# A graph kernel's third pass: gathered chunks multiplied eight dense batches later

## The chip, the cores and the metric

The kernel runs on one core of a Trainium2 chip. Five engines of that core matter: TensorE (PE in the profile; PEld is its weight load), VectorE (DVE), ScalarE (ACT), GpSimd (POOL) and SyncE (SP). Each engine works through its own instructions in the order in which they are written, and the engines meet at semaphores only. The metric is the device time of one execution in microseconds (us). Before the change, three executions took 1948.52, 1948.9 and 1953.03 us; the median is 1948.9 us.

## The reference, cut to what matters

Two graph layers follow one another on a graph of 3125 nodes with 128 features and 103125 edges, sorted by their target node. The stage touched here is the end of the first layer, its last three lines:

```python
h = jnp.maximum(_layernorm(x, axis=-1), 0.0)
# in _L0_gnn_ref(h, edge_weight1, W1, b1, W2, b2, src, dst):
h = _graph_conv(feat, W1, b1, src, dst, out_norm, in_norm, n)   # first pass over the edges
h = jax.nn.relu(h)
h = _graph_conv(h, W2, b2, src, dst, out_norm, in_norm, n)      # second pass
msg = h[src] * eweight                                          # third pass
return jax.ops.segment_sum(msg, dst, num_segments=n)
...
x = x + (the result above)
# then layernorm, relu and the second layer (16 relations, a time term), which is not touched
```

So the third pass computes, for every node, the sum over its incoming edges of an edge weight times the row of `h` at the edge's source.

## The kernel before, in words

The 3125 nodes are padded to 3200 (25 tiles of 128). The targets are cut into 8 groups of 400 nodes. The third pass (`q == 2`) does the sum in two ways at the same time:

- **Dense, groups 0 to 5.** A weighted adjacency matrix is built and then multiplied with `H`. One group is 20 batches, so there are 120 dense batches in all. For a batch, DVE writes one-hot matrices (`onehots_weighted`: five tensor_tensor instructions on lines 866, 868 and 871), PE multiplies them (`build`, 30 matmuls on line 1444), and ACT copies the bank to the matrix (`take`, line 1240). The matrix of a group is multiplied with the 25 tiles of `H` while the next group is built (`apply`, line 1474). The last dense group, number 5, has no next group to hide behind. It is multiplied in four parts (`apply_part`, line 1487): ten matmuls in each of its batches 6 to 19, and 60 more behind its last batch.
- **Gathered, groups 6 and 7.** The edges of the last 800 targets are 196 chunks of 128 edges (VN = 196). POOL gathers the 128 source rows of a chunk from DRAM with one indirect DMA (line 557) into a ring of 20 slots. DVE writes the chunk's weighted one-hot for 16 targets, for 7 chunks in one step (`gathered_onehots`, lines 950 and 953). PE multiplies row and one-hot into banks 6 and 7 (`gathered`, lines 1540 and 1547). ACT empties those banks (`take_gathered`).

What sets the order is a fixed order written out on each engine. PE does, in one batch: build, apply (or apply_part), then the gathered chunks that belong to that batch. A step is 4 batches and 7 chunks, so there are 1.75 chunks to a batch. PE waits for a chunk's rows at the first chunk of every five only (`v_landed`, one semaphore for each five slots of the ring), and POOL may fill a slot when PE has used it (`v_used`). A wait for rows stops everything that stands behind it on PE, the next build too. DVE, which may be two batches ahead of PE and no more, then stops as well.

The gathers read `h` from DRAM, which SP writes from `H` when the second pass is over (line 441). PE's first gathered chunk therefore stands right behind the time of that write.

Names used below: VT = 7 (chunks of a step), DSTEPS = 30 (steps of 4 dense batches), RJ = 5 (chunks under one landing semaphore), VRING = 20 (slots). Batch b of the text is group b // 20, batch b % 20 of it, both from 0. Chunks are counted from 0.

Of the kernel before, what the change touches and what calls it, by code (L numbers as in the profile page):

```python
# [37 lines left out]
def gnn_kernel(nc, x, src, dst, etype, eweight, eweight1, W1, b1, W2, b2, basis, comp, root, bias, tp_w, tp_b,  # L38
# [28 lines left out]
    GB = NBATCH // NG  # L67
# [14 lines left out]
    RSLOTS = NT * BLC  # L82
# [20 lines left out]
    V0 = VD // P * BLC + min(n for n in range(BLC) if RANGE[n] + RD > VD % P)  # L103
    VN = (NT - 1) * BLC + LASTC - V0
    VB = VD // P
    VRING = 20
    DSTEPS = ND * GB // 4
    VT = -(-VN // DSTEPS)
    assert V0 + DSTEPS * VT <= RSLOTS and VN >= (DSTEPS - 2) * VT
    VBASE = [(V0 + n) // BLC * P + RANGE[(V0 + n) % BLC] - VD for n in range(VN)]  # L110
    VLAST = [max(n for n in range(VN) if VBASE[n] // GD <= k) for k in range(NG - ND)]
    VFIRST = [min(n for n in range(VN) if (VBASE[n] + RD - 1) // GD >= k) for k in range(NG - ND)]
# [19 lines left out]
    with ExitStack() as ctx:  # L132
# [170 lines left out]
        v_ring = h3_words[:, 0:VRING * F].rearrange("p (n f) -> p n f", f=F)  # L303
        v_oh, v_eq = (h3_words[:, VRING * F + a * RD * VT:VRING * F + b * RD * VT] for a, b in ((0, 2), (2, 3)))
        v_oh = v_oh.rearrange("p (a d j) -> p a d j", a=2, j=VT)
        v_eq = v_eq.rearrange("p (d j) -> p d j", j=VT)
        v_end = VRING * F + 3 * RD * VT + 2 * VRING
        v_ix = h3_words[:, v_end - 2 * VRING:v_end].bitcast(I32)
# [303 lines left out]
        def _(dve):  # L612
# [248 lines left out]
            def onehots_weighted(b, k):  # L861

                c0 = b * (4 * BW) + k * BW
                dve.wait_ge(s_built, b * 4 + (NBATCH + 4 + k - 1))
                dve.wait_ge(s_oh, b * 4 + (NBATCH + k - 1))
                v.tensor_tensor(w_eq[:, k % 2], iotas(P, BW // 2, 1, WC), pairs(keyB[:, ds(c0, BW)], WC),
                                ALU.is_equal).then_inc(s_weq, 1)
                v.tensor_tensor(w_lo[:, k % 2], iotas(P, BW // 2, 0, P), pairs(loB[:, ds(c0, BW)], P), ALU.is_equal)
                dve.wait_ge(s_weq, b * 4 + (k + 1))
                for part in range(3):  # L870
                    last = v.tensor_tensor(w_dh[:, k % 2, part], w_eq[:, k % 2],  # L871
                                           pairs(w_part[:, part, ds(c0, BW)], WC), ALU.mult)
                last.then_inc(s_oh, 1)
# [60 lines left out]
            def fast_weighted_onehots():  # L934
                dve.wait_ge(s_built, NBATCH + 4)
                dve.wait_ge(s_wr, 1)
                dve.wait_ge(s_pdv, 2 * NT)
                rest = ew1C[:, 0:WN]
                for k in range(2):
                    v.tensor_copy(w_part[:, k, :], rest).then_inc(s_wpart, 1)  # L940
                    dve.wait_ge(s_wpart, 2 * k + 1)
                    v.tensor_tensor(rest, rest, w_part[:, k, :], ALU.subtract).then_inc(s_wpart, 1)
                    dve.wait_ge(s_wpart, 2 * k + 2)
                v.tensor_copy(w_part[:, 2, :], rest).then_inc(v_ready, 1)
                dve.wait_ge(v_ready, 1)

                def gathered_onehots(b, half):

                    dve.wait_ge(v_used, b * VT + (VRING - VT))
                    v.tensor_tensor(v_eq, iota_f[:, 0:RD].unsqueeze(2).to_broadcast([P, RD, VT]), colR[:, ds(b * VT + V0, VT), 1].unsqueeze(1).to_broadcast(  # L950
                        [P, RD, VT]), ALU.is_equal).then_inc(v_eqs, 1)
                    dve.wait_ge(v_eqs, b + 1)
                    v.tensor_tensor(v_oh[:, half], v_eq, ew1R[:, ds(b * VT + (V0 - VB * BLC), VT)].unsqueeze(
                        1).to_broadcast([P, RD, VT]), ALU.mult).then_inc(v_ohs, 1)

                def step(b, half):
                    gathered_onehots(b, half)
                    for k in range(4):
                        onehots_weighted(b, k)

                with dve.Fori(0, DSTEPS // 2) as i:
                    for half in range(2):
                        step(i * 2 + half, half)
                if DSTEPS % 2:
                    step(DSTEPS - 1, 0)

            for q in range(3):
                with dve.If(fast == 1):
# [199 lines left out]
        def _(act):  # L1168
# [19 lines left out]
            for to in (keyB, loB, ew1C):  # L1188
                for t0 in range(0, WT, 4):
                    n = min(4, WT - t0)  # L1190
# [78 lines left out]
            for q in range(3):  # L1269
                with act.If(fast == 1):  # L1270
                    groups = ND if q == 2 else NG
                    for g in range(groups):
                        for j in range(GB // 4):
                            if q != 1:
                                take(q, g, j)

                            for k in range(NG - ND - 1):
                                if q == 2 and g * (GB // 4) + j == VLAST[k] // VT + 1:
                                    take_gathered(k)
                        if g > 0:  # L1280
                            take_agg(q, g - 1)
                    take_agg(q, groups - 1)
                    if q == 2:
                        take_gathered(NG - ND - 1)
                with act.Else():
                    if q == 0:
                        act.wait_ge(g_sq, 1)
                        a.activation(sc2, sc2, ACT.Sqrt).then_inc(g_sq, 1)
                        act.wait_ge(g_rows, 80)
                        a.activation(g_ew, g_ew, ACT.Exp, bias=tw[0:EP, 6:7], scale=tw[0:EP, 5:6]).then_inc(g_ready, 1)  # L1290
                    general_take(q, q).then_inc(s_agg, ND if q == 2 else NG)
                    if q == 2:
                        act.sem_inc(v_agg, NG - ND)
                if q == 0:
                    for t in range(NT):
                        act.wait_ge(s_pdv, t + 1)
                        last = a.activation(H[:, t, :], H[:, t, :], ACT.Relu, scale=onorm[:, t:t + 1])
                        if t % TP == TP - 1:
                            last.then_inc(s_h, 1)
# [67 lines left out]
        def _(pe):  # L1367
# [184 lines left out]
            for q in range(3):  # L1552
                with pe.If(fast == 1):
                    groups = ND if q == 2 else NG
                    for g in range(groups + 1):
                        for i in range(GB):
                            if g < groups and q != 1:
                                build(q, g, i)

                            part, piece_ = divmod(i - 6, 5)  # L1560
                            if q == 2 and g == ND - 1 and 0 <= part:
                                for hi in range(piece_ * TP, (piece_ + 1) * TP):
                                    apply_part(part, hi)
                            if q == 2 and g == ND and i == 0:
                                for part, first in ((2, 4 * TP), (3, 0)):
                                    for hi in range(first, NT):
                                        apply_part(part, hi)

                            if g > 0 and not (q == 2 and g == ND):
                                for hi in range(NT * max(i - 1, 0) // (GB - 1), NT * i // (GB - 1)):  # L1570
                                    apply(q, g - 1, hi)
                            if q == 2:
                                batch = g * GB + i
                                for n in range(VT * batch // 4, min(VT * (batch + 1) // 4, VN)):
                                    gathered(n)
                with pe.Else():
                    general_pass(q, q)
                pe.wait_ge(s_agg, q * NG + (ND if q == 2 else NG))
                if q == 2:
                    pe.wait_ge(v_agg, NG - ND)  # L1580
                for t in range(NT):
                    if q * NT + t >= 2:
                        pe.wait_ge(s_pdv, q * NT + t - 1)
                    tile = aggT[:, t * P:(t + 1) * P]
                    if q < 2:
                        mm = t_.matmul(bank[6 + t % 2][:, 0:F], tile, (W1s, W2s)[q], start=True, stop=True)
                    else:
                        mm = t_.transpose(bank[6 + t % 2][:, 0:F], tile, ident)
                    mm.then_inc(s_pmm, 1)
# [126 lines left out]
```

## Time and profile before

| what | value |
|---|---|
| profiled execution, device time | 1949.09 us |
| its span, first to last instruction | 1947.3 us |
| median of three executions | 1948.9 us |
| mean granted TensorE clock | 0.833 of full speed |
| PE busy in the span | 1520.6 us (78%) |
| DVE busy | 1200.2 us (62%) |
| POOL busy | 1147.1 us (59%) |
| ACT busy | 354.4 us (18%) |
| third pass, first one-hot to last group-5 matmul | about 503 us to 828.5 us of the span |

The chain that ended last belongs by 29% to POOL, 28% to PE, 17% to DVE, 15% to issue and 7% to DMA. These shares are averages over stages with different limits; the stage of this change is one sixth of the span. "Issue" is time in which an engine waited for nothing that the profile shows; POOL's short gap ahead of every gather is of that kind.

### The profile page before, as it was taken

Reading aid. Unit: us, or ns where it says so; the run is one execution under the profiler, and the core shown is the slowest. Engines: PE = TensorE matmul, PEld = TensorE weight load, DVE = VectorE, ACT = ScalarE, POOL = GpSimd, SP = SyncE. Lnnn points to the kernel's source line nnn. Section 1 sums busy time; section 2 is a strip of 40 time slices with the busy share of each in tenths; the row PEclk is TensorE's granted clock in tenths of the full one; section 3 lists DMA queues with packets and bytes.
Section 4 is the critical chain, followed back from the end, with each engine's and each line's share of the span. In section 5 each row is a group of like instructions: output and inputs, shape, how many; then the busy total and the mean of one; then the engine's idle time right before and its main releaser. Section 6 shows DMA issues by size and latency. Waiting matters only on the chain.

```text
span 1947.3 us, 42943 instructions
## 1 busy us (share of the span) xinstructions
PE 1520.6 (78%) x16187; PEld 1121.5 (58%) x16187; DVE 1200.2 (62%) x3771; ACT 354.4 (18%) x820; POOL 1147.1 (59%) x1099
## 2 busy tenths in 40 slices
PE   3635999499588888948887887888788878887886
PEld 3633665255476766825665665566556656665664
DVE  7869996900789898563465555455554545465554
ACT  7053554000122222130000000000000010000000
POOL 1503003930477777027777777777777777777772
PEclk9976999799669998956787887787877887787887
DMA  4301300040211111023223222222223222222231
GB/s 115 86 11 54 133 28 15 0 181 31 62 47 48 46 50 47 9 63 79 80 80 81 78 80 78 80 79 79 79 81 79 79 79 79 80 80 81 79 80 35
DMA packets 65418, 133.03 MB, mean 68 GB/s; under 512 B 19891, under 2 KB 45478, under 8 KB 64055
## 3 DMA queue, kind: packets, MB, share of 16 engines
q0 software_dynamic: 47280, 99.19, 19.0%
q1 hardware_dynamic: 18052, 32.56, 5.0%
q8 instruction: 70, 1.15, 0.2%
q14 instruction: 16, 0.13, 0.0%
HBM read 114.44 MB, written 17.24 MB: 68 GB/s over the span
## 4 chain that ended last, share of the span: by engine, by line
POOL 29%; PE 28%; DVE 17%; issue 15%; DMA 7%; ACT 4%; DVEq 1%; POOLq 0%; SPq 0%; ACTq 0%
POOL arena L581 21%; PE bank L1628 8%; POOL H L557 7%; PE bank L1470 6%; DMA arena<-table_scratch,arena 4%; DVE oh_words L857 4%; DVE arena L1069 3%; PE bank L1648 3%; PE bank L1631 2%; ACT oh_words L1175 2%; PE bank L1474 2%; PE bank L1633 2%; PE bank L1444 1%; DVE H L384 1%; DMA H<-table_scratch,H 1%
## 5 line engine op out<-in xcount | busy, mean ns | idle before, releaser
L581 POOL DMA_INDIRECT arena<-table_scratch,arena x831 | 796.3, 958 | 267.3 <-issue 246.9
L1628 PE MATMUL bank<-arena 128*128 128x256 bf16 (+15 forms) x3369 | 595.6, 284 | 43.3 <-DMA arena<-table_scratch,arena 43.0
L1631 PE MATMUL bank<-arena 128*128 128x48 bf16 x2493 | 510.1, 226 | 0.0
L1628 PEld LDWEIGHTS bank<-arena 128*128 128x128 bf16 x3369 | 315.7, 111 | 127.7 <-DMA arena<-table_scratch,arena 55.1
L1044 DVE TENSOR_TENSOR arena<-arena 128x80 bf16<-128x80 bf16 (+1 forms) x342 | 86.3, 294 | 373.8 <-PE bank L1633 373.7
L1631 PEld LDWEIGHTS bank<-arena 128*128 128x128 bf16 x2493 | 279.2, 112 | 1.5
L1470 PE MATMUL bank<-arena,H 128*128 128x400 bf16 x1200 | 237.3, 344 | 26.6 <-DVE H L384 26.6
L557 POOL DMA_INDIRECT H<-table_scratch,H x196 | 211.0, 1077 | 64.8 <-issue 53.3
L1328 ACT COPY arena<-bank 128x512 f32<-128x512 f32 x98 | 59.0, 602 | 880.0 <-PE bank L1633 880.0
L1048 DVE TENSOR_SCALAR arena<-iota_h,arena 128x256 bf16<-128x256 int16 x831 | 180.7, 295 | 0.0
L1470 PEld LDWEIGHTS bank<-arena,H 128*128 128x128 bf16 x1200 | 110.3, 100 | 102.2 <-issue 20.5
L1633 PE MATMUL bank<-arena 128*16 128x16 bf16 x831 | 157.2, 189 | 0.0
L1633 PEld LDWEIGHTS bank<-arena 128*16 128x16 bf16 x831 | 79.7, 96 | 131.7 <-issue 106.2
L1069 DVE SCALAR_TENSOR_TENSOR arena<-bank,arena 128x128 f32<-128x128 f32 x400 | 140.8, 352 | 14.2
L1616 PE MATMUL bank<-clear,zerob 128*128 128x512 bf16 x98 | 49.0, 500 | 112.3 <-DVE arena L1051 112.3
L1444 PE MATMUL bank<-oh_words 128*128 128x50 bf16 x3600 | 123.6, 192 | 12.0 <-DVE oh_words L871 11.9
L1444 PEld LDWEIGHTS bank<-oh_words 128*128 128x128 bf16 x3600 | 122.8, 104 | 15.6 <-DVE oh_words L871 12.8
L871 DVE TENSOR_TENSOR oh_words<-w_eq,H 128x500 bf16<-128x500 bf16 x360 | 128.3, 410 | 0.0
L857 DVE TENSOR_TENSOR oh_words<-iota,loB 128x2560 bf16<-128x2560 bf16 x80 | 118.8, 1485 | 2.5 <-ACTq L1225 1.8
L1240 ACT COPY arena<-bank 128x500 f32<-128x500 f32 x120 | 69.0, 575 | 259.4 <-PE bank L1444 247.3
L1474 PE MATMUL bank<-arena,H 128*128 128x400 f32 x250 | 112.5, 553 | 0.0
L1547 PEld LDWEIGHTS bank<-H 128*128 128x128 f32 x400 | 69.1, 217 | 75.2 <-DMA H<-table_scratch,H 44.4
(251 smaller groups left out, 1829.7 us busy)
## 6 DMA issues: line engine op xcount, KB each, us to landing
arena<-table_scratch,arena POOLq DMA_INDIRECT x831
spill_scratch<-arena SPq DMA_DIRECT2D x4, 2500.0 KB, 7.8
arena<-spill_scratch SPq DMA_DIRECT2D x4, 2500.0 KB, 8.7
H<-table_scratch,H POOLq DMA_INDIRECT x196
table_scratch<-H SPq DMA_DIRECT2D x5, 480.0 KB, 3.4
table_scratch<-H SPq DMA_DIRECT2D x1, 1600.0 KB, 7.1
out_dram<-arena SPq DMA_DIRECT2D x24, 64.0 KB
edge_scratch<-arena SPq DMA_DIRECT2D x1, 1160.2 KB
```

Of the source, the lines that this page charges most:

```text
L557: g.indirect_dma_start(v_ring[:, n, :], None, table_dram, bass.IndirectOffsetOnAxis(ap=v_ix[:, half * VRING + n:half * VRING + n + 1], axi ...
L581: g.indirect_dma_start(ring[:, n, :], None, table3, bass.IndirectOffsetOnAxis(ap=idxs[:, n:n + 1], axis=0)).then_inc(landed[n // RJ], 16)
L857: v.tensor_tensor(oh_lo_b[:, half], iotas(P, HB // 2, 0, P), pairs(loB[:, ds(c0, HB)], P), ALU.is_equal)
L871: last = v.tensor_tensor(w_dh[:, k % 2, part], w_eq[:, k % 2], pairs(w_part[:, part, ds(c0, BW)], WC), ALU.mult)
L1048: v.tensor_scalar(oh_seg[:, to, j, :], iota_h, now[:, n + j, 0:1], None, ALU.is_equal)
L1069: v.scalar_tensor_tensor(fin[:, r % 2, :], bank[4 + r // 4][:, (r % 4) * F:(r % 4 + 1) * F], inv[:, 1, r:r + 1], fin[:, (r + 1) % 2, :], A ...
L1444: mm = t_.matmul(to, w_lo[:, i % 2, w // 2, :, w % 2], w_dh[:, i % 2, part, w // 2, :, w % 2], start=(part == 0), stop=(part == 2))
L1470: mm = t_.matmul(to, H3[:, hi, k * F:(k + 1) * F], block, start=(hi == 0 and k == 0), stop=(hi == NT - 1 and k == 2))
L1474: mm = t_.matmul(to, H[:, hi, :], block, start=(hi == 0), stop=(hi == NT - 1))
L1628: t_.matmul(bank[q % 2][:, (a0 - q * QD) * R:(a1 - q * QD) * R], row, seg[:, (a0 - d0) * R:(a1 - d0) * R], start=False, stop=False, skip_g ...
L1631: t_.matmul(bank[2][:, 0:3 * P].rearrange("p (k d) -> p k d", d=P)[:, :, d0:d0 + RD], row, tim, start=False, stop=False, skip_group_check= ...
L1633: t_.matmul(bank[2][0:R, 3 * P + d0:3 * P + d0 + RD], typ, rel, start=False, stop=False, skip_group_check=True).then_inc(s_used, 1)
```

## The change

The gathered chunks get a lag of two steps (VLAG = 2), that is eight dense batches. PE multiplies chunk n in the batch that stands eight later than before; DVE writes the gathered one-hots of step s ahead of dense step s + 2 instead of dense step s; ACT empties the first gathered bank two steps later. The number of gathered steps falls from 30 to 28, and 28 steps of 7 are just the 196 chunks. Dense batches keep their order. The order and number of POOL's gathers and of all of SP's transfers is as it was.

```diff
@@ -105,8 +105,10 @@
     DSTEPS = ND * GB // 4
-    VT = -(-VN // DSTEPS)
-    assert V0 + DSTEPS * VT <= RSLOTS and VN >= (DSTEPS - 2) * VT
+    VLAG = 2
+    VSTEPS = DSTEPS - VLAG
+    VT = -(-VN // VSTEPS)
+    assert V0 + VSTEPS * VT <= RSLOTS and VN >= (VSTEPS - 2) * VT
@@ -953,16 +955,17 @@
-                def step(b, half):
-                    gathered_onehots(b, half)
+                def dense_step(b):
                     for k in range(4):
                         onehots_weighted(b, k)
 
-                with dve.Fori(0, DSTEPS // 2) as i:
+                for b in range(VLAG):
+                    dense_step(b)
+                with dve.Fori(0, VSTEPS // 2) as i:
                     for half in range(2):
-                        step(i * 2 + half, half)
-                if DSTEPS % 2:
-                    step(DSTEPS - 1, 0)
+                        gathered_onehots(i * 2 + half, half)
+                        dense_step(i * 2 + (half + VLAG))
+                assert VSTEPS % 2 == 0
@@ -1275,7 +1278,7 @@
-                                if q == 2 and g * (GB // 4) + j == VLAST[k] // VT + 1:
+                                if q == 2 and g * (GB // 4) + j == VLAST[k] // VT + 1 + VLAG:
                                     take_gathered(k)
@@ -1570,8 +1573,8 @@
                             if q == 2:
-                                batch = g * GB + i
-                                for n in range(VT * batch // 4, min(VT * (batch + 1) // 4, VN)):
+                                batch = g * GB + i - 4 * VLAG
+                                for n in range(max(VT * batch // 4, 0), min(VT * (batch + 1) // 4, VN)):
                                     gathered(n)
```

PE at the start of the third pass, before. L1444 is the build of one batch (banks 0 to 3 in turn), L1547 the gathered chunks of that batch (rows from the ring, which lies in the memory of `H3`):

```order
L1444 MATMUL bank0<-oh_words 128x50 x30
L1540 MATMUL bank6<-clear,zerob 128x400
L1547 MATMUL bank6<-H3 128x3
L1444 MATMUL bank1<-oh_words 128x50 x30
L1547 MATMUL bank6<-H3 128x7
L1547 MATMUL bank6<-H3 128x10
L1444 MATMUL bank2<-oh_words 128x50 x30
```

The same place in the changed kernel (its lines are 3 higher). The builds of batches 0 to 8 are written one behind the other; the last six of the nine are shown:

```order
L1447 MATMUL bank3<-oh_words 128x50 x30
L1447 MATMUL bank0<-oh_words 128x50 x30
L1447 MATMUL bank1<-oh_words 128x50 x30
L1447 MATMUL bank2<-oh_words 128x50 x30
L1447 MATMUL bank3<-oh_words 128x50 x30
L1447 MATMUL bank0<-oh_words 128x50 x30
L1543 MATMUL bank6<-clear,zerob 128x400
L1550 MATMUL bank6<-H3 128x3
L1447 MATMUL bank1<-oh_words 128x50 x30
L1550 MATMUL bank6<-H3 128x7
```

The first gathered chunk moved from behind the first build to behind the ninth.

PE near the end of the third pass, before: batch 111 (the last one with gathered chunks) and the two behind it. L1487 is a part of group 5, L1474 the apply of group 4:

```order
L1444 MATMUL bank3<-oh_words 128x50 x30
L1487 MATMUL bank5<-arena,H 128x100 x5
L1474 MATMUL bank4<-arena,H 128x400
L1547 MATMUL bank7<-H3 128x16 x2
L1444 MATMUL bank0<-oh_words 128x50 x30
L1487 MATMUL bank5<-arena,H 128x100 x5
L1474 MATMUL bank4<-arena,H 128x400
L1444 MATMUL bank1<-oh_words 128x50 x30
```

The end of the third pass in the changed kernel: batches 118 and 119 and the 60 matmuls of the last two parts (in this list one entry is two matmuls of the trace):

```order
L1447 MATMUL bank2<-oh_words 128x50 x30
L1490 MATMUL bank5<-arena,H 128x100 x5
L1477 MATMUL bank4<-arena,H 128x400
L1550 MATMUL bank7<-H3 128x16 x2
L1447 MATMUL bank3<-oh_words 128x50 x30
L1490 MATMUL bank5<-arena,H 128x100 x5
L1477 MATMUL bank4<-arena,H 128x400 x2
L1550 MATMUL bank7<-H3 128x16 x2
L1490 MATMUL bank5<-arena,H 128x100 x30
```

Batches 112 to 119, which held no gathered chunk before, now hold the last 14.

## Rows read from the trace of the kernel before

**Rows 1.** Windows view: busy time (instructions) in five stretches of the third pass.

```profile
core 0: us, PE busy (x) PEld busy (x) DVE busy (x) ACT busy (x) POOL busy (x), PEclk, DMA share, GB/s
506.00:520.00 14.00, 7.39 (x126) 6.96 (x127) 7.71 (x20) 1.73 (x3) 10.81 (x11) 0.50 0.18 46
520.00:580.00 60.00, 48.85 (x796) 44.29 (x794) 52.79 (x130) 13.81 (x24) 46.18 (x45) 0.64 0.19 47
660.00:760.00 100.00, 87.53 (x1484) 69.66 (x1484) 89.56 (x221) 24.71 (x44) 76.91 (x74) 0.97 0.19 49
760.00:779.40 19.40, 15.55 (x220) 12.19 (x219) 15.09 (x38) 4.20 (x8) 14.89 (x15) 0.82 0.17 45
779.40:821.70 42.30, 42.30 (x623) 36.12 (x623) 28.69 (x70) 8.05 (x14) 4.24 (x4) 1.00 0.04 10
```

**Rows 2.** Waits view, PE, 500 to 830 us: total, times, longest.

```profile
PE bank L1547 <- DMA H<-table_scratch,H: 42.0, 28, 6.3
```

**Rows 3.** Groups of instructions, third pass: POOL's gathers; busy, mean ns, idle before.

```profile
L557 POOL DMA_INDIRECT H<-table_scratch,H x196 | 211.0, 1077 | 64.8 <-issue 53.3 <-PE bank L1547 6.6 <-POOL H L550 4.9
```

**Rows 4.** Timeline of POOL: start, duration, instruction, idle time before it.

```profile
506.14 1.19 POOL L557 DMA_INDIRECT H<-table_scratch,H  x1 [0.85 <-POOL H L550]
510.51 0.94 POOL L557 DMA_INDIRECT H<-table_scratch,H  x1 [0.30 <-issue]
515.50 0.94 POOL L557 DMA_INDIRECT H<-table_scratch,H  x1 [0.30 <-issue]
...
528.95 0.98 POOL L557 DMA_INDIRECT H<-table_scratch,H  x1 [0.30 <-issue]
...
540.88 1.01 POOL L557 DMA_INDIRECT H<-table_scratch,H  x1 [0.31 <-issue]
...
753.60 1.09 POOL L557 DMA_INDIRECT H<-table_scratch,H  x1 [0.30 <-issue]
...
760.59 1.09 POOL L557 DMA_INDIRECT H<-table_scratch,H  x1 [0.31 <-issue]
...
768.78 1.30 POOL L557 DMA_INDIRECT H<-table_scratch,H  x1 [0.31 <-issue]
...
783.74 1.09 POOL L557 DMA_INDIRECT H<-table_scratch,H  x1 [0.30 <-issue]
```

**Rows 5.** Timeline of PE, same columns.

```profile
514.38 0.58 PE L1547 MATMUL bank<-H 128*128 128x3 f32 x2 [6.33 <-DMA H<-table_scratch,H]
...
763.50 0.37 PE L1547 MATMUL bank<-H 128*128 128x16 f32 x2 [1.30 <-DMA H<-table_scratch,H]
...
771.72 1.04 PE L1547 MATMUL bank<-H 128*128 128x16 f32 x4 [2.55 <-DMA H<-table_scratch,H]
772.60 1.41 PE L1444 MATMUL bank<-oh_words 128*128 128x50 bf16 x30
...
776.93 1.41 PE L1444 MATMUL bank<-oh_words 128*128 128x50 bf16 x30
...
779.41 0.93 PE L1444 MATMUL bank<-oh_words 128*128 128x50 bf16 x30
...
788.88 0.92 PE L1444 MATMUL bank<-oh_words 128*128 128x50 bf16 x30
...
791.88 0.92 PE L1444 MATMUL bank<-oh_words 128*128 128x50 bf16 x30
...
804.50 0.93 PE L1444 MATMUL bank<-oh_words 128*128 128x50 bf16 x30
...
807.14 0.93 PE L1444 MATMUL bank<-oh_words 128*128 128x50 bf16 x30
...
821.69 6.84 PE L1487 MATMUL bank<-arena,H 128*128 128x100 f32 x60
```

**Rows 6.** Timeline of DVE, same columns.

```profile
503.25 0.37 DVE L950 TENSOR_TENSOR H<-iota_f,colR 128x112 f32<-128x112 f32 x1 [0.39 <-DVE H L944]
...
516.47 0.42 DVE L866 TENSOR_TENSOR w_eq<-iota,keyB 128x500 bf16<-128x500 bf16 x1 [6.10 <-PE bank L1444]
...
528.74 0.36 DVE L950 TENSOR_TENSOR H<-iota_f,colR 128x112 f32<-128x112 f32 x1
...
537.78 0.35 DVE L950 TENSOR_TENSOR H<-iota_f,colR 128x112 f32<-128x112 f32 x1
```

## The prediction

> **What bounds the kernel now.** I read the windows view first, cut at the borders of the third pass. From 660 to 760 us, where the pass runs evenly, PE is busy 87.5 us of 100, DVE 89.6 and POOL 76.9 [rows 1]. None looks full. But POOL's busy time leaves out the 0.30 us that stand ahead of every gather whether anything is late or not [rows 4]: 74 x 0.30 = 22.2 us, and 76.9 + 22.2 = 99.1. So POOL is the engine without slack. Its 196 gathers were idle for 64.8 us in all, and 53.3 of that is this fixed gap ("issue"); the 6.6 us put down to PE are such gaps of 0.30 too, or stand beside an index copy [rows 3]. The first gather starts at 506.14, the last at 783.74: 277.6 / 195 = 1.42 us from one to the next.
>
> The waits view names the other side: PE stood 42.0 us, 28 times, before gathered matmuls, for rows that had not landed [rows 2]. Three such waits are shown: 6.33 us at 514.38, and the last two, that end at 763.50 and 771.72 [rows 5]. Landing takes 2.9 us from the start of the last gather of a five: 760.59 to 763.50, 768.78 to 771.72 [rows 4, 5].
>
> So in one step (4 dense batches, 7 chunks) POOL needs 7 x 1.42 = 9.96 us; DVE needs 9.04 (from one gathered one-hot at 528.74 to the next at 537.78, without a wait) [rows 6]; PE needs 87.5 / (100 / 9.96) = 8.7 [rows 1]. POOL sets the pace of the dense work as well, because build and gathered chunks stand in one queue on PE. From batch 106 on it is different: each batch has its ten matmuls of group 5 more, PE is busy 42.30 of 42.30 us [rows 1], and the gathers are ahead. This tail (batches 106 to 119) sets the end of the pass. Everything behind it, the normalisation, the table and the third stage, hangs on it in a line, so a shift of the end of the pass is a shift of the end of the kernel.
>
> **The change part by part.**
>
> *PE's order, the main term.* POOL's list of gathers is untouched and already runs without pause, so chunk n lands when it did, up to small slips. What moves is the dense batch that has to wait for it. Before, the last wait was that of chunk 180, in batch 103; two batches later the tail began, at 779.41 [rows 5]. After, batch b waits for the chunk that batch b - 8 waited for. The last five that is needed ahead of batch 106 opens with chunk 170, in batch 105 (7 x 97 / 4 = 169.75). Its last gather, chunk 174, started at 753.60 [rows 4]; the rows are there at 753.60 + 2.91 = 756.5, and with chunk 170's matmuls (0.2) batch 106 starts at 756.7. Can PE and DVE be there so early? DVE starts its first dense batch at 503.25 instead of behind the gathered one-hot [rows 6]; 105 batches are 26.25 steps, at 9.04 that is 237.3, so 740.6, and some 3 us for PE behind it: 743.5, before 756.5. PE needs less than DVE. So it still waits there, and POOL sets the start of the tail: 779.41 - 756.7 = 22.7 us earlier.
>
> *POOL's pace under a busier DVE.* While DVE waited, gathers came every 1.25 us (510.51 to 515.50, four of them); while it worked without pause, every 1.49 (528.95 to 540.88, eight, with one index copy among them) [rows 4]. The change takes DVE's early waits away: the one of 6.10 us [rows 6], and in all 14.0 - 7.7 = 6.3 us up to 520 and 60.0 - 52.8 = 7.2 us from 520 to 580 [rows 1]. In those 13.5 us POOL made 13.5 / 1.25 = 10.8 gathers, each of which would now take 0.17 (to the mean) or 0.24 us more: 1.8 to 2.6. I take 2.0. The bounds: 0, if the pace does not depend on DVE, and 175 x (1.49 - 1.42) = 12 us, if all the gathers up to chunk 174 ran as in the busy stretch. Nearest is the small end, since from 580 us on DVE waits in both kernels for the same reason. The Trainium skill, "SBUF — State Buffer", section "Who interferes with whom", says that DVE and GpSimd share one pair of ports, that tensor_tensor has no mode that holds both, and infers that it takes only the read side while descriptors for gathers need the write side. All of DVE's instructions in the loop are tensor_tensor, so by that rule the slip is 0 and the gain 2 us more; the 1.25 against 1.49 us in the rows speaks for a small slip, and I keep the rows' value.
>
> *The clock behind the last wait.* After the wait that ends at 771.72, the builds of batches 104 and 105 took 1.41 us instead of 0.93: TensorE had fallen to its lower level (mean 0.82 from 760 to 779.4, against 1.00 behind it) [rows 1, 5]. The two batches took 779.41 - 772.60 = 6.8 us, where 2 x 8.7 / 4 = 4.4 is usual. These 2.4 us are in the 22.7. After a last wait at 756.5 the fall may come again or not (most of the 28 waits had none: the mean is 0.97 from 660 to 760). I take half: 1.2 us less gain, bounds 0 and 2.4.
>
> *The tail becomes longer.* Batches 112 to 119 now hold 14 chunks that they did not. A batch with two chunks took 791.88 - 788.88 = 3.00 us, one of the same kind without took 807.14 - 804.50 = 2.64 [rows 5]: 0.18 a chunk, 14 x 0.18 = 2.5 us, in full on the path since PE never idles there. The rows do not stop it again: in the tail PE takes a chunk every 3.2 / 1.75 = 1.8 us, POOL makes one in 1.42, and the last gather (783.74, landed about 789 with the slip) is needed in batch 119, at about 759.9 + 13 x 3.2 = 801.
>
> *What costs nothing.* The two DVE steps that go (28 for 30) stood in the tail, where DVE is busy 28.7 of 42.3 us [rows 1]. ACT empties bank 6 two steps later, in a place where PE has used its last chunk already; that bank is not needed again in the pass, and ACT is busy 8.1 us of those 42.3. DVE's wait for the other half of the one-hot buffer moves along with PE's gathered chunks, so it stays as long satisfied as before; behind it stands the next dense step, which PE would wait for within two batches. DVE's list gets eight dense batches written out ahead of its loop, which adds no work. If the cover of any of these failed it would show as one wait of 1 to 2 us, not repeated.
>
> *The sum*, against the profiled execution of 1949.09 us (0.2 over the median of 1948.9): 22.7 - 2.0 - 1.2 = 19.5 us at the start of the tail, less 2.5 in it: 17.0 us. 1949.1 - 17.0 = 1932.1, so 1932. The first wait of 6.33 us and most waits up to about 600 us disappear; then PE has caught up with POOL (it gains 9.96 - 9.04 = 0.9 us a step on a lead of about 7.5) and waits as it did. The gain is not the 42 us of waits, it is the 14 chunks of lead at 1.42 = 20 us, less what is lost at the end.
>
> **The rivals.**
> - *Gathers slow down as much as the busy stretch says*: slip 12 instead of 2, gain 7, 1942 us. For it: 1.49 in that stretch. Against: the mean over the pass, at DVE 90% busy, is 1.42.
> - *POOL is not what paces the dense work; only the opening wait goes.* Then 6.3 us less the 2.5 of the longer tail: gain 4, 1945 us. For it: PE and DVE are both near 90% busy. Against: 99.1 of 100 us on POOL, and waits for rows up to 771.72.
> - *Slower: gathers are held up by a DVE that never rests.* Place: POOL from 506 us on. The point from which it decides: a mean spacing over 1.42 + 17.0 / 175 = 1.52 us. At the 1.30 + 0.31 = 1.61 of a slow one [rows 4] it is 175 x 0.19 = 33 us, net 16 slower, 1965 us. Against: gathers this slow are single ones.
> - *Slower: the tail falls to the lower clock level.* 42.3 + 2.5 = 44.8 us at 1.41 / 0.93 = 1.52 of the time: 23 more, so 6 slower, 1955 us. Against: the tail ran at 1.00 with PE full [rows 1].
> - That the lag does not do what it says is excluded by the order: nine builds stand ahead of the first gathered chunk, and no new wait stands among them.
>
> **How the numbers follow.** Forecast (1925 to 1939) 0.70; slower gathers (1942) 0.12; only the opening wait 0.08; held-up gathers 0.05; low clock 0.05. A change of under 0.3% (5.8 us) can hardly be told from none. Faster by more: 0.70, 0.10 of the second, 0.03 of the third: 0.83. Within: 0.02 + 0.05 + 0.02 of the last two: 0.09. Slower: 0.08. The range reaches from the sum without slip and clock loss and a little of POOL's spread, 1924, to the slow-gather case and half of the third, 1944.
>
> **What would show it right or wrong.** Right: the first gather still near 506, its spacing 1.42 to 1.44; no wait for rows before about 590 us; the waits of PE on rows about half in number and in time (15 to 18, 20 to 25 us); the first ten-matmul part (batch 106) near 760; a tail near 45 us with PE full; the last 60 matmuls near 805. The third stage, from the first table gather on, as long as before. Wrong: a spacing over 1.5; waits for rows as many as before; a tail over 50 us; or a gap at DVE's one-hots in the tail.

## The result, and the profile after

The changed kernel took 1943.45 us (median of 8 runs, 1940.1 to 1946.85), the kernel before beside it 1948.71 us (8 runs). The ratio is 0.9972, with a 95% interval of 0.9959 to 0.9984: a gain of 5.3 us, between 3 and 8. The forecast was a gain of 17. The range held the time, but the gain that I gave a chance of 0.70 did not come; what came is just under the 0.3% by which I cut faster from no change. The profiled execution of after took 1941.9 us (span 1940.1, mean granted clock 0.839), so the two profiled executions are 7.2 us apart; the traces explain these 7.2.

First the windows of [rows 1], cut at the same times in the trace after:

```profile
core 0: us, PE busy (x) PEld busy (x) DVE busy (x) ACT busy (x) POOL busy (x), PEclk, DMA share, GB/s
506.00:520.00 14.00, 9.66 (x206) 8.79 (x205) 13.81 (x35) 4.04 (x7) 13.70 (x2) 0.50 0.02 6
520.00:580.00 60.00, 48.65 (x803) 43.17 (x800) 52.63 (x130) 13.83 (x24) 46.48 (x44) 0.67 0.18 47
...
660.00:760.00 100.00, 87.56 (x1464) 69.68 (x1463) 89.93 (x222) 24.43 (x43) 76.62 (x75) 0.96 0.19 48
760.00:779.40 19.40, 18.85 (x309) 16.03 (x307) 16.95 (x42) 4.07 (x8) 14.62 (x16) 0.98 0.17 46
779.40:821.70 42.30, 41.28 (x541) 36.77 (x541) 20.39 (x49) 7.86 (x15) 13.46 (x13) 1.00 0.10 23
```

The first row has the answer in it. DVE is busy 13.81 us of 14 where it was busy 7.71, as the change intends. But POOL shows two instructions where it had 11, and is busy 13.70 us with them; the DMA share falls from 0.18 to 0.02. One gather began in that time. From 660 to 760 us next to nothing is different.

The timeline of POOL (start, duration, instruction, idle time before) shows which instruction it is, against [rows 4]:

```profile
505.49 1.21 POOL L559 DMA_INDIRECT H<-table_scratch,H  x1 [0.85 <-POOL H L552]
507.00 13.06 POOL L559 DMA_INDIRECT H<-table_scratch,H  x1 [0.30 <-issue]
520.36 1.30 POOL L559 DMA_INDIRECT H<-table_scratch,H  x1 [0.30 <-issue]
...
795.57 0.94 POOL L559 DMA_INDIRECT H<-table_scratch,H  x1 [0.30 <-issue]
```

The second gather of the pass took 13.06 us; the first took 1.21. Its idle time before is the usual 0.30 us: it was not waiting for a semaphore, it ran that long. All the gathers behind it are later by that: the last starts at 795.57, 11.83 later than in before. The group of the gathers says the same, 12.2 us more busy time in the same 196 instructions, with the idle time as it was [rows 3]:

```profile
L559 POOL DMA_INDIRECT H<-table_scratch,H x196 | 223.2, 1139 | 64.9 <-issue 55.5 <-POOL H L552 6.5 <-PE bank L1550 2.9
```

What was DVE doing? Its timeline, the first and the last instructions of the eight leading dense batches and the two gathered one-hots behind them:

```profile
502.44 0.42 DVE L868 TENSOR_TENSOR w_eq<-iota,keyB 128x500 bf16<-128x500 bf16 x1
502.77 0.82 DVE L870 TENSOR_TENSOR oh_words<-iota,loB 128x1280 bf16<-128x1280 bf16 x1
503.51 1.07 DVE L873 TENSOR_TENSOR oh_words<-w_eq,H 128x500 bf16<-128x500 bf16 x3
504.49 0.41 DVE L868 TENSOR_TENSOR w_eq<-iota,keyB 128x500 bf16<-128x500 bf16 x1
...
517.89 1.06 DVE L873 TENSOR_TENSOR oh_words<-w_eq,H 128x500 bf16<-128x500 bf16 x3
518.87 0.35 DVE L952 TENSOR_TENSOR H<-iota_f,colR 128x112 f32<-128x112 f32 x1
519.37 0.28 DVE L955 TENSOR_TENSOR H<-H,ew1R 128x112 f32<-128x112 f32 x1
```

From 502.44 on, each instruction begins a little before the record of the one ahead of it ends (503.51 + 1.07 = 504.58, the next at 504.49). The first instant at which DVE has nothing under way is between the two gathered one-hots, where the second waits for the first: 518.87 + 0.35 = 519.22, the next at 519.37. The long gather ends at 507.00 + 13.06 = 520.06, 0.69 us after that gap. In the kernel before, DVE had a wait of 6.10 us behind three dense batches [rows 6]. Those three (504.08 to 510.36) follow each other without a gap too, and yet the second and third gather passed beside them:

```profile
507.63 1.17 POOL L557 DMA_INDIRECT H<-table_scratch,H  x1 [0.30 <-issue]
509.11 1.09 POOL L557 DMA_INDIRECT H<-table_scratch,H  x1 [0.30 <-issue]
```

So a gapless DVE does not hold every gather beside it; keep this for the end of the experiments.

PE, against [rows 2, 5]. First the waits (total, times, longest), then the timeline:

```profile
PE bank L1550 <- DMA H<-table_scratch,H: 32.8, 26, 2.9
```

```profile
525.94 0.59 PE L1550 MATMUL bank<-H 128*128 128x3 f32 x2 [2.28 <-DMA H<-table_scratch,H]
...
768.70 0.40 PE L1550 MATMUL bank<-H 128*128 128x16 f32 x2 [0.54 <-DMA H<-table_scratch,H]
768.94 0.93 PE L1447 MATMUL bank<-oh_words 128*128 128x50 bf16 x30
769.72 1.34 PE L1490 MATMUL bank<-arena,H 128*128 128x100 f32 x10
...
813.66 6.92 PE L1490 MATMUL bank<-arena,H 128*128 128x100 f32 x60
```

| place | before | after | difference, us |
|---|---|---|---|
| last gather starts | 783.74 | 795.57 | +11.8 |
| batch 106 starts (tail) | 779.41 | 768.94 | -10.5 |
| last 60 matmuls start | 821.69 | 813.66 | -8.0 |
| from the tail's start to the last 60 | 42.28 | 44.72 | +2.4 |
| end of the span | 1947.3 | 1940.1 | -7.2 |

By this sum the tail would have begun 10.5 + 11.8 = 22.3 us earlier without the long gather; the main term of the forecast was 22.7.

### The profile page after: what moved, and what is told of

It reads as the page before. It is cut to its first block, busy times and chain, and to the rows that moved or that the text cites. A ratio compares the mean times of both kernels' runs of the same rounds, so it can differ in the third digit from the quotient of the medians.

```text
span 1940.1 us, 42859 instructions
## 1 busy us (share of the span) xinstructions
PE 1507.2 (78%) x16187; PEld 1114.0 (57%) x16187; DVE 1198.7 (62%) x3767; ACT 354.7 (18%) x820; POOL 1164.3 (60%) x1099
## 4 chain that ended last, share of the span: by engine, by line
POOL 37%; PE 22%; issue 17%; DVE 13%; DMA 6%; ACT 3%; POOLq 1%; DVEq 1%; SPq 0%; ACTq 0%
POOL arena L583 28%; POOL H L559 8%; PE bank L1473 6%; PE bank L1631 5%; DMA arena<-table_scratch,arena 4%; DVE oh_words L859 4%; PE bank L1651 2%; ACT oh_words L1178 2%; DVE H L386 1%; PE bank L1634 1%; PE bank L1490 1%; POOL arena L511 1%; DVE arena L1072 1%; DVE aggT L382 1%; PE bank L1477 1%
## 5 line engine op out<-in xcount | busy, mean ns | idle before, releaser
L1631 PE MATMUL bank<-arena 128*128 128x256 bf16 (+15 forms) x3369 | 589.1, 282 | 56.8 <-DMA arena<-table_scratch,arena 56.8
L559 POOL DMA_INDIRECT H<-table_scratch,H x196 | 223.2, 1139 | 64.9 <-issue 55.5
L1447 PE MATMUL bank<-oh_words 128*128 128x50 bf16 x3600 | 125.3, 193 | 15.5 <-DVE oh_words L873 15.4
```

Of the source, the lines that this page charges most:

```text
L559: g.indirect_dma_start(v_ring[:, n, :], None, table_dram, bass.IndirectOffsetOnAxis(ap=v_ix[:, half * VRING + n:half * VRING + n + 1], axi ...
L1447: mm = t_.matmul(to, w_lo[:, i % 2, w // 2, :, w % 2], w_dh[:, i % 2, part, w // 2, :, w % 2], start=(part == 0), stop=(part == 2))
L1631: t_.matmul(bank[q % 2][:, (a0 - q * QD) * R:(a1 - q * QD) * R], row, seg[:, (a0 - d0) * R:(a1 - d0) * R], start=False, stop=False, skip_g ...
```

## The experiments

In all of them the question is the 13.06 us. Each time of the kernel before was taken on the same chip as that of the kernel it stands against; a trace is one execution.

**Is it the code that is written out?** The two leading steps as a loop of two turns:

```diff
-                for b in range(VLAG):
-                    dense_step(b)
+                with dve.Fori(0, VLAG) as i:
+                    dense_step(i)
```

> The changed kernel with the two leading dense steps of VectorE as a loop of two turns instead of written out; nothing else differs. In the changed kernel the second gather of GpSimd took 13.06 us (507.00 to 520.06), all of it beside the eight written-out dense batches. Theory A (written-out VectorE code holds the gather: its operations follow each other with no register instruction between them): with a loop the second gather takes about 1.2 us, no gather over 2 us, the last one starts about 784 instead of 795.6, and the kernel takes 12 us less than the changed one, about 1931 to 1932. Theory B (it is the missing f32 operation of the gathered one-hots, which lets GpSimd in): nothing of the kind stands in the lead either way, the second gather is held until about 519, and the time stays at 1943. Theory C (the second gather waits for something that is not VectorE, as the end of the table's write): also 1943.

Measured: 1940.2 us (9 runs) against 1944.26, ratio 0.9974, interval 0.9963 to 0.9985, like the change itself. POOL's timeline:

```profile
506.77 1.55 POOL L559 DMA_INDIRECT H<-table_scratch,H  x1 [0.85 <-POOL H L552]
508.62 13.05 POOL L559 DMA_INDIRECT H<-table_scratch,H  x1 [0.30 <-issue]
521.98 1.30 POOL L559 DMA_INDIRECT H<-table_scratch,H  x1 [0.30 <-issue]
```

The gather is held as long. The reverse was tried too, the kernel before with all of DVE's 30 steps written out:

```diff
-                with dve.Fori(0, DSTEPS // 2) as i:
-                    for half in range(2):
-                        step(i * 2 + half, half)
-                if DSTEPS % 2:
-                    step(DSTEPS - 1, 0)
+                for i in range(DSTEPS):
+                    step(i, i % 2)
```

> The kernel before with VectorE's 30 steps of the third pass all written out instead of in a loop of 15 turns; order and waits as before. Theory A: gathers are held whenever VectorE runs without a stop, and get in when it waits for TensorE, which itself waits for rows: many gathers of 3 to 10 us, last gather far behind 784, kernel slower by 20 us or more. Theory B: every step has its f32 operations, so nothing changes: 1949 within 3 us, longest gather under 2 us. Theory C: 1949.

Measured: 1945.22 us (one run) against 1944.26. None of the 196 gathers took 3 to 10 us, as theory A wanted; but the second one, of which theory B said under 2, took 2.49. POOL, then DVE:

```profile
507.33 2.49 POOL L557 DMA_INDIRECT H<-table_scratch,H  x1 [0.30 <-issue]
```

```profile
507.94 1.06 DVE L871 TENSOR_TENSOR oh_words<-w_eq,H 128x500 bf16<-128x500 bf16 x3
517.05 0.42 DVE L866 TENSOR_TENSOR w_eq<-iota,keyB 128x500 bf16<-128x500 bf16 x1 [8.05 <-PE bank L1441]
```

It ends at 509.82, 0.82 us after DVE came to its wait (507.94 + 1.06 = 509.00). So it seems to have been held as well, only shortly, where the same kernel with the loop held none. A loop does not prevent the hold (13.05 us above), and written-out code alone does not make it long; whether the form has a part in which gather is held, two single executions do not show.

**Is it the gapless stretch?** Written out again, but each leading batch waits until the one before it is done:

```diff
                 for b in range(VLAG):
-                    dense_step(b)
+                    for k in range(4):
+                        dve.wait_ge(s_oh, NBATCH + 4 * b + k)
+                        onehots_weighted(b, k)
```

> The changed kernel, with the eight leading batches still written out on VectorE, but each of them waits until all of the batch before it is finished (a wait on the one-hot semaphore with a constant), so that VectorE has a break of some 0.1 to 0.2 us at each batch. Theory A: the gather gets in at the first break, no gather over 3 us; the lead is 1 to 2 us longer, the kernel about 1932. Theory B and theory C: the second gather takes 12 to 14 us as before, 1943 to 1945.

Measured: 1930.01 us (4 runs) against 1944.26, ratio 0.9925 (0.9907 to 0.9942). POOL's timeline:

```profile
505.71 1.34 POOL L559 DMA_INDIRECT H<-table_scratch,H  x1 [0.85 <-POOL H L552]
507.35 0.94 POOL L559 DMA_INDIRECT H<-table_scratch,H  x1 [0.30 <-issue]
508.60 1.09 POOL L559 DMA_INDIRECT H<-table_scratch,H  x1 [0.30 <-issue]
```

No gather of the pass takes over 1.6 us, and the time falls by 10.2 us against the loop version of the same series, in which the gather was held. The eight waits cost DVE next to nothing: a batch starts 0.03 us behind the end of the one ahead instead of 0.09 before it. The last 60 matmuls start at 802.90; my forecast for the change was "near 805".

**One gap or all of them?** The first three batches without a gap, one wait ahead of batch 3, and none behind it:

```diff
+                        if 4 * b + k == 3:
+                            dve.wait_ge(s_oh, NBATCH + 3)
```

> The changed kernel with one break only in VectorE's lead: batch 3 waits until batches 0 to 2 are finished; batches 4 to 7 then run without a gap. Known so far: the second gather is held until VectorE has a gap. Theory D (only the second gather, the one behind a long idle time of GpSimd, can be held so; later ones get in between two VectorE instructions): it ends about 1 us behind the break, at most 3 us long, and the gathers behind it take 0.9 to 1.6 us although VectorE has no gap for 8 us; the kernel is within 1 us of the one with eight breaks, about 14 us under the kernel before. Theory E (any gather that starts in a stretch without a gap is held; in the running loop the gap between the two gathered one-hot instructions of each step hides it): the third or fourth gather is held until about 519, 8 to 9 us, and the kernel is 4 to 6 us under the kernel before.

Measured: 1929.46 us (4 runs) against 1943.72, ratio 0.9926 (0.991 to 0.9943). DVE at the gap, then POOL:

```profile
507.98 1.06 DVE L873 TENSOR_TENSOR oh_words<-w_eq,H 128x500 bf16<-128x500 bf16 x3
509.08 0.42 DVE L868 TENSOR_TENSOR w_eq<-iota,keyB 128x500 bf16<-128x500 bf16 x1
```

```profile
507.37 2.50 POOL L559 DMA_INDIRECT H<-table_scratch,H  x1 [0.30 <-issue]
510.17 0.94 POOL L559 DMA_INDIRECT H<-table_scratch,H  x1 [0.30 <-issue]
511.42 1.01 POOL L559 DMA_INDIRECT H<-table_scratch,H  x1 [0.30 <-issue]
...
518.24 1.09 POOL L559 DMA_INDIRECT H<-table_scratch,H  x1 [0.30 <-issue]
```

A gap of 0.04 us (507.98 + 1.06 = 509.04 to 509.08) is enough: the second gather ends 0.79 us behind it. And the gathers after that run beside a DVE without a gap until 519.8 and take about 1 us each. So one gap buys what eight did; it is not that every gather in a gapless stretch is held.

**Which instructions hold it?** Two versions without any wait put one more DVE instruction behind each leading batch. One is another two-input tensor_tensor on f32, like the gathered one-hots; the other a memset, which reads nothing from SBUF:

```diff
+                        v.tensor_tensor(spare, iota_f[:, 0:RD].unsqueeze(2).to_broadcast([P, RD, VT]),
+                                        colR[:, ds(V0, VT), 1].unsqueeze(1).to_broadcast([P, RD, VT]), ALU.is_equal)
```

> The changed kernel, leading batches written out, with one f32 operation of the kind of the gathered one-hots (112 columns, result unused) behind each of the eight batches, without any wait. Theory B: that operation lets the gather in, second gather at most 3 us, kernel near 1933. Theory A: it is one more operation without a gap, the second gather is held 12 to 16 us, until the loop begins (the lead is about 8 x 0.36 = 3 us longer), kernel 1943 to 1947. Theory C: held about 13 us too, not longer with the lead.

Measured: 1940.66 us (one run) against 1944.26. POOL, then DVE:

```profile
506.74 15.01 POOL L560 DMA_INDIRECT H<-table_scratch,H  x1 [0.30 <-issue]
```

```profile
520.57 0.35 DVE L953 TENSOR_TENSOR H<-iota_f,colR 128x112 f32<-128x112 f32 x1
521.06 0.28 DVE L956 TENSOR_TENSOR H<-H,ew1R 128x112 f32<-128x112 f32 x1
```

The gapless stretch became longer, and the gather with it: it ends at 521.75, again 0.69 us behind the second gathered one-hot's start. That excludes that the length is POOL's own.

```diff
+                        v.memset(spare, 0.0)
```

> The changed kernel with a memset of 112 columns (an instruction that reads nothing from SBUF; its output is not used) behind each of the eight leading batches, no wait added. Theory P (the gather waits for VectorE's two-input instructions to leave the shared read side free): the memset lets it in, second gather at most 3 us, kernel 12 us under the changed one. Theory Q (it needs a moment in which VectorE does nothing, whatever the instruction): held until the loop begins, 13 to 15 us, time as the changed kernel's.

Measured: 1928.6 us (one run) against 1943.72. DVE, then POOL:

```profile
507.12 0.15 DVE L966 MEMSET spare<- 128x112 f32 x1
507.19 0.35 DVE L869 TENSOR_TENSOR w_eq<-iota,keyB 128x500 bf16<-128x500 bf16 x1
```

```profile
507.52 1.57 POOL L560 DMA_INDIRECT H<-table_scratch,H  x1 [0.30 <-issue]
509.39 1.07 POOL L560 DMA_INDIRECT H<-table_scratch,H  x1 [0.30 <-issue]
```

DVE still never rests, and nothing is held for long: an idle DVE is not needed. How the memset does it the trace does not show. The second gather ran from 507.52 to 509.09, between two memsets (the one shown ends at 507.27, the next starts at 509.23), so none of them ran inside it. That what matters is an instruction's two SBUF inputs is argued from this run and the one before it, one execution each; an instruction with one input was not tried.

**Is it that gather?** Two gathers of rows of `x` were put ahead of the stretch, so that the pass's own gathers were no longer POOL's first:

```diff
+                for j in range(2):
+                    g.indirect_dma_start(early_rows[:, j, :], None, x, bass.IndirectOffsetOnAxis(
+                        ap=srcC[:, j:j + 1], axis=0)).then_inc(s_early, 16)
+                pool.wait_ge(s_early, 32)
```

> The changed kernel; GpSimd makes two extra gathers (rows of the input x into a tile that nobody reads) when the second pass is over, about 8 us ahead of the first real one, while the table is still written. Theory F (what is held is the second gather behind a long idle time): the two real first gathers are now the third and fourth and take about 1.2 us; if one is held it is the second extra one, and shortly, as VectorE has gaps between its casts there; kernel 12 us under the changed one. Theory G (what counts is VectorE's gapless stretch alone): one of the first three real gathers is held until about 519 as in the changed kernel, no gain.

Measured: 1943.18 us (one run) against 1943.72. Neither theory came out as stated. POOL:

```profile
500.37 1.02 POOL L550 DMA_INDIRECT early_rows<-in_x_dram,srcC  x1 [0.30 <-issue]
506.21 14.21 POOL L559 COPY H<-srcC 128x20 int32 x1 [4.82 <-DMA early_rows<-in_x_dram,srcC]
521.25 1.57 POOL L566 DMA_INDIRECT H<-table_scratch,H  x1 [0.82 <-POOL H L559]
```

No gather is long now, but the index copy ahead of the first one is: 14.21 us for a copy of 20 columns (the nine others of this kernel took 0.23 to 0.65). It ends at 520.42, in the gap of that kernel's two gathered one-hots. So what is held need not be a gather.

**POOL's list itself.** Since POOL paces the pass, its other cost was tried: the ten index copies, each with a wait behind it (0.85 us ahead of the first gather [rows 4]). Here the 196 gathers are written out and take their index columns from the list of sources; DVE has the eight waits of above:

```diff
-                    g.tensor_copy(v_ix[:, half * VRING:half * VRING + count],
-                                  srcC[:, ds(i * (2 * VRING) + (V0 + half * VRING), count)]).then_inc(v_ixs, 1)
-                    pool.wait_ge(v_ixs, i * 2 + (half + 1))
...
+                for n in range(VN):
+                    if n % RJ == 0:
+                        pool.wait_ge(v_used, n + RJ)
+                        pool.sem_inc(s_gate, 1)
+                    g.indirect_dma_start(v_ring[:, n % VRING, :], None, table_dram, bass.IndirectOffsetOnAxis(
+                        ap=srcC[:, V0 + n:V0 + n + 1], axis=0)).then_inc(v_landed[n % VRING // RJ], 16)
```

> The kernel with eight breaks, and GpSimd's 196 gathers written out, each with its index column taken from srcC itself, so that the ten copies of index columns (and the waits on them) go. Theory R (GpSimd's spacing sets the start of the tail): a copy costs 0.8 us of spacing (2.12 us from gather to gather across a copy, 1.3 without), eight of them stand ahead of chunk 174, so the tail starts 6.4 us earlier and the kernel is 6 us under the one with eight breaks, about 20 us under the kernel before. Theory S (VectorE's 9.04 us a step or TensorE sets it, once the second gather is not held): the gain is under 2 us.

Measured: 1922.83 us (4 runs) against 1943.72, ratio 0.9892 (0.9876 to 0.9909). PE's timeline:

```profile
749.52 0.40 PE L1537 MATMUL bank<-H 128*128 128x16 f32 x2 [0.61 <-DMA H<-table_scratch,srcC]
750.53 1.34 PE L1477 MATMUL bank<-arena,H 128*128 128x100 f32 x10
...
794.47 6.92 PE L1477 MATMUL bank<-arena,H 128*128 128x100 f32 x60
```

The tail begins 8.0 us earlier than with one gap and copies (there the first ten-matmul part is at 758.52), and still right behind a wait for rows. This is the fastest version of the study, 20.9 us ahead of the kernel before and 6.6 ahead of the one with one gap; theory R had 6 against the one with eight. The edit also writes POOL's loop out, but that is not the gain: from one gather to the next it is 1.39 us here, and 1.38 in the kernel before where no copy stands between, against 2.0 to 2.6 across a copy.

The same list of POOL was run without any gap in DVE's lead, and in the kernel before, without the lag:

> The changed kernel with POOL's 196 gathers written out and their index columns taken from the list of sources directly (no index copies), and DVE's eight leading dense batches without any break. Theory S (a POOL instruction that reads its indices from SBUF is held beside DVE's gapless two-input instructions, whether an index copy stands ahead of it or not): the second or third gather takes 10 to 15 us, and only the copies' price comes off the changed kernel: 1943.4 - 7.2 = about 1936 us, part of batch 106 near 763. Theory T (the hold needs the index copy: gathers alone pass): no gather over 3 us, and the time is that of the version with breaks and without copies, 1922 to 1925 us, part of batch 106 near 750.

> The kernel before, with POOL's 196 gathers written out and their index columns taken from the list of sources directly; no lag. If POOL paces the dense work in the kernel before too, all of the copies (10 of about 0.8 us, some 8 of them ahead of the last wait) come off: 1943.7 - 6 to 7 = about 1937 us, last gather near 777 instead of 783.74, last 60 matmuls near 815 instead of 821.69. If POOL does not pace it (the rival of the prediction by which only the opening wait counts): within 2 us of the kernel before.

Measured, against 1946.51: 1936.51 us (4 runs; ratio 0.995, 0.9934 to 0.9967) without a gap, 1936.64 us (4 runs; ratio 0.9953, 0.9935 to 0.997) without the lag. POOL in the first of the two:

```profile
504.99 15.38 POOL L552 DMA_INDIRECT H<-table_scratch,srcC  x1 [98.28 <-DMA table_scratch<-H]
520.67 1.07 POOL L552 DMA_INDIRECT H<-table_scratch,srcC  x1 [0.30 <-issue]
```

Now the very first gather is held, for 15.38 us, with no copy ahead of it: the hold does not need the copy. In the kernel before without copies the last gather starts at 775.97 (783.74 before, 7.8 us earlier), and the gain of some 9 us is above the 6 to 7 expected: its builds behind the last wait took 0.93 us at a granted clock of 1.00, so the 2.4 us that before lost there [rows 1, 5] are probably the rest. And the two times are the same: with the hold in it, eight batches of lag were worth nothing there.

What the runs settle: in this lead of two-input tensor_tensor instructions that follow each other without a gap, one instruction of POOL is held until DVE leaves a gap, and the hold grows with what is left of the stretch; that costs 10 to 11 us here. A single gap near its beginning, or memsets in the row, keep it short. What stays open: why it is the second gather in one kernel, the first in another and a copy in a third; why none is held later, beside the gapless stretches of the loop (in the kernel with one gap, 509.1 to 519.8); and why none is held in the kernel before, beside three gapless batches, where one was, shortly, with its loop written out. So the gapless row was present at every hold, but it is not the whole condition. No run told these apart, and the reason inside the chip is not measured here.

## Why the prediction was right or wrong

- **POOL sets the pace: held.** Shown by the index copies, which only POOL executes: without them the kernel before gains 9 us. The rival by which only the opening wait counts falls with that.
- **The main term, 22.7 us: held.** The order moved as the rows said. With the hold broken by one gap, batch 106's ten matmuls start at 758.52, and at 758.95 with eight; the forecast was "near 760". Waits for rows fell to 14 (17.6 us) and 10 (13.4 us) there, a little below the 15 to 18 (20 to 25 us) forecast, and the first comes at 629.48 and 630.03, as "none before about 590" said; in the change itself it came at 525.94. One detail differs: in those two kernels the last wait for rows ends at 744.06 and 744.32, and PE reaches batch 106 without another; with the memsets it does wait there (0.57 us, to 756.72).
- **POOL's pace under a busier DVE, 2.0 us: this step failed.** It cost 11.8 us (the last gather's delay), and one instruction has it all: 13.06 us against a mean of 1.08 [rows 3]. I had the right resource and the wrong law: I took mean spacings, 1.25 and 1.49 us, from a stretch in which DVE waited and one in which its loop ran, and multiplied their difference by the 10.8 gathers beside it. (Part of that difference was not DVE's: without the index copy among the eight, the 1.49 is 1.40.) For the pace alone the size was about right: with one gap and with eight, chunk 174 is gathered from 754.74 and 754.97, 1.1 and 1.4 us later than in before. What the term lacked is the one hold. The upper bound of 12 us holds the number by chance, as it was reckoned as a small slip spread over 175 gathers. From the third gather to the last the spacing is (795.57 - 520.36) / 193 = 1.43 us, as forecast. The change made a stretch that the trace of before does not have, eight dense batches (16.4 us) without a gap; before, DVE waited behind the third [rows 6]. Why a gather is held in the one and none in the other stays open; that the long row is what prolongs it, the gaps and the longer row show.
- **The rival "held up by a DVE that never rests"** named the mechanism and missed its form. It wanted a mean spacing over 1.52 us; over all gathers it was (795.57 - 505.49) / 195 = 1.49. I should have priced one hold as long as the gapless stretch, up to 16 us, and given it more than 0.05.
- **The page I weighed.** The Trainium skill, "SBUF — State Buffer", section "Who interferes with whom", gives as an inference why tensor_tensor was not seen to stall DMA; the 13.06 us, and the 15.38 without a copy, speak against taking the slip as 0 here. The same section's sentence "A DVE instruction with two SBUF inputs contends with a GpSimd instruction that reads SBUF", which I passed over, agrees with the kernels in which one was held (15.01 us beside two-input instructions alone, 1.57 in a row with memsets); in the kernel before, gathers beside such instructions took 1.17 and 1.09. It also says of two-port modes that whoever issues first has the pair "for the whole instruction"; here POOL was kept out over some 30 instructions in a row.
- **The clock, 1.2 us: none in the change.** Behind the last wait the build took 0.93 us; the mean granted clock from 760 to 779.4 is 0.98. In the kernel with eight waits the low level did come, 0.82 from 740 to 759. Both ends of the bounds were seen.
- **The longer tail, 2.5 us: held**, 2.4 in the table. PE ran through it at 1.00.
- **What costs nothing: held.** PE waited for DVE's one-hots more often than before (15 times and 15.4 us for 7 times and 11.9), but most of the added ones are seven of 0.62 us in the lead, where PE needs no gathered rows yet; from 768.94 to 813.66 PE is busy 44.72 of 44.72 us. From the end of the 60 matmuls to the end of the span it is 1118.7 us before and 1119.5 after.

With the failed term at what it measured the sum reads 22.7 - 11.8 - 2.4 = 8.5 us for the profiled pair, which is 7.2 apart. With the hold gone the runs give 0.9925, or 14.6 us (11 to 18), for the 17.0 forecast.

## What to carry to other kernels

When a change takes an engine's waits away, ask what those waits let in: the trace of before cannot show a stretch that it does not have, and a mean spacing from a stretch with gaps says nothing of one without. Beside gathers on GpSimd, break a long row of two-input VectorE instructions with one short wait or an instruction that reads nothing; here a gap of 0.04 us gave back about 10 us. It lay beside POOL's second gather, the one that was held; a single gap at another place was not tried. And where one engine paces a stage, look at its own list too: ten small copies were worth 9 us, the lag 5 with its hold and 14 to 15 without.

## What the runs showed of the hardware

- One GpSimd instruction took 13.06, 13.05, 15.01, 14.21 and 15.38 us in five kernels, a gather in four of them and a copy of 20 columns in one, each time until VectorE's first gap. In the three with the second gather held, it ended 0.69 us after the first instruction behind the gap began.
- Not every gather beside a gapless row is held: beside three such batches in the kernel before, two took 1.17 and 1.09 us, and with one gap the seven that start from 510.17 to 518.24 took 0.94 to 1.09.
- The profile books such a hold as busy time of the instruction, not as a wait: the idle time ahead of it is the usual 0.30 us, and no releaser is named. It is seen by the instruction count of a window (2 where 11 were), not by its busy share.
